# A gated scan and channel-mix layer: written-out instruction orders, a channel-first copy of x, and a native fp32 value product

## What was changed

The loops go: every engine's eight steps are written out as a list of calls, in an order of its own that mixes steps. The host also passes x with channels first (`xT`), and the gate is used in that layout, so that neither gated x nor the decay is transposed. For steps 0 and 1 the gate comes from a matmul with Wg spread over 128 columns; for the others from DVE's dot products, whose 512 results go to a row in DRAM and come back spread over all partitions. The gate times x moves from ACT to POOL, and `1 - gate` is made in SBUF, from where the scan now reads everything. The Wv product is native fp32, without high and low parts; the Wout product of steps 0 and 1 and the Wk product of step 0 are too. The output bias is added to x by an accumulating transfer instead of by a matmul. The statistics of two 256-channel tiles come from one instruction over 512 interleaved elements, without aggregation. The second norm moves from POOL to ACT, all low parts of mixed to DVE. Wout and Wv products have two banks each of their own; the transposed y, the mixed k and the r product share two, Wk has two. x has five buffers, its channel-first copy four, y and the outputs three.

```diff
-                for k in range(TILES):
-                    last = t.transpose(decay_ps[b][:, k * P:(k + 1) * P],
-                                       gate[b][:, 2, k:k + 1].to_broadcast([P, P]), ident[:, :])
...
-                        if bias:
-                            t.matmul(columns, ones[:, :], bout_parts[:, :], start=True, stop=False)
...
+            def scatter(s):
+                sp.wait_ge(s_gate_cols, s - len(WIDE_LOGITS) + 1)
...
+                sp.dma_start(gate_rows[s % 2].rearrange("(k p) -> p k", p=P), gate[s % 2][:, 1, :],
+                             allow_slow_non_contiguous=True).then_inc(s_scatter[s % 2], 16)
...
+            def spread(s):
...
+                sp.dma_start(gate_wide[s % 2][:, :], gate_rows[s % 2:s % 2 + 1, :].to_broadcast([P, GROUP])).then_inc(s_spread[s % 2], 16)
...
+            def add_bias(s):
...
+                gp.dma_start(flat(x_tok[s % X_BUFS]), flat(bias_tiles), accum_op=ALU.add).then_inc(s_biased[s % X_BUFS], 16)
...
+            def gated(s, h):
...
+                gp.tensor_tensor(gx[s % 2][:, h, :], x_chan[s % XT_BUFS][:, h, :], gate_wide[s % 2][:, :],
+                                 ALU.mult).then_inc(s_gated, 1)
...
+            def mixed_high(s, i):
...
+                    one = sc.activation(mixed_hi[:, i, :], y_bank[i][:, :], ACT.Copy)
...
+            def scan(s, n):
...
+                    last = v.tensor_tensor_scan(hidden[s % 2][:, n, :], decay_wide[s % 2][:, :], gx[s % 2][:, n, :],
+                                                hidden[s % 2][:, n, GROUP - 1:GROUP], ALU.mult, ALU.add)
...
+            def stats1(s, p):
...
+                v.bn_stats(stats[0][s % 2][:, p, :], pair_mixed(y_tok[s % ROW_BUFS], p)).then_inc(s_stats1, 1)
...
+            def mixed_low(s, i):
...
+                    one = v.tensor_tensor(mixed_lo[:, i, :], y_bank[i][:, :], mixed_hi[:, i, :].bitcast(F32), ALU.subtract)
...
+            def v_prod(s, p):
+                pe.wait_ge(s_wv, 16)
+                pe.wait_ge(s_square, upto(s, p + 1 if halved(s) else 2))
...
+                if s >= 1:
+                    pe.wait_ge(s_gate_v, upto(s - 1, p + 1))
+                for k in (2 * p, 2 * p + 1):
+                    for h in range(HALVES):
+                        last = t.matmul(v_bank[p][:, (k % 2) * C:(k % 2 + 1) * C], k_act[s % 2][:, h, k * P:(k + 1) * P], wv[:, h, :],
+                                        start=(h == 0), stop=(h == HALVES - 1))
+                last.then_inc(s_v, 1)
...
+            attn(4, 0); attn(4, 1); r_prod(2, 0); k_start(2); transpose_y(3, 0); k_prod(2, 0); k_prod(2, 1)
+            r_prod(2, 1); attn(5, 0); transpose_y(3, 1); v_prod(2, 0); v_prod(2, 1); attn(5, 1); r_prod(3, 0)
...
```

More of the change, by code:

```diff
@@ L31, with upto, halved, build @@
 EPS = 1e-5
[L32 to L51, removed]
+STEPS = 8
+FIRST, LAST = 0, STEPS - 1
+NATIVE_ATTN = (0, 1)
+WIDE_LOGITS = (0, 1)
+X_BUFS, XT_BUFS, ROW_BUFS = 5, 4, 3
+def upto(s, n=2):
+    return 2 * s + n
+def halved(s):
+    return s in (FIRST, LAST)
+def build(nc, x, xT, cols, Wg, WoutT, bout, WrT, WkT, WvT, gate_rows, out):
     B, T, C = x.shape
     HALVES = C // P
-    STEPS = B * T // GROUP
-    assert B == 2 and C == 2 * P and T % GROUP == 0 and STEPS >= 6
+    assert B == 2 and C == 2 * P and B * T == STEPS * GROUP
     x_steps = x.rearrange("b (j k p) c -> b j p k c", p=P, k=TILES)
+    xT_steps = xT.rearrange("b (h p) (j t) -> b j p h t", p=P, t=GROUP)
     out_steps = out.rearrange("b (j k p) c -> b j p k c", p=P, k=TILES)
@@ L83, in build @@
         wk_lo = sb("wk_lo", [P, HALVES, C], F32R)
[L84 to L94, removed]
+        bias = sb("bias", [P, 1, C])
+        bias_tiles = sb("bias_tiles", [P, TILES, C])
@@ L117, in build @@
[L117 to L122, removed]
+        col = sb("col", [P, 7])
+        one_minus_mu = sb("one_minus_mu", [P, 4])
+        mu, wg, bg_col = col[:, 0:4], col[:, 4:6], col[:, 6:7]
+        x_tok = [sb(f"x_tok{i}", [P, TILES, C]) for i in range(X_BUFS)]
@@ new lines, in build @@
+        x_chan = [sb(f"x_chan{i}", [P, HALVES, GROUP]) for i in range(XT_BUFS)]
+        dot_terms = [sb(f"dot_terms{b}", [P, TILES, C]) for b in range(2)]
+        gate = [sb(f"gate{b}", [P, 2, TILES]) for b in range(2)]
+        wg_row = sb("wg_row", [P, C])
+        decay_wide = [sb(f"decay_wide{b}", [P, GROUP]) for b in range(2)]
+        gate_wide = [sb(f"gate_wide{b}", [P, GROUP]) for b in range(2)]
+        gx = [sb(f"gx{b}", [P, HALVES, GROUP]) for b in range(2)]
+        hidden = [sb(f"hidden{b}", [P, HALVES, GROUP]) for b in range(2)]
@@ L144, in build @@
+        y_bank = [psum(f"y_bank{h}") for h in range(2)]
+        k_bank = [psum(f"k_bank{h}") for h in range(2)]
+        attn_bank = [psum(f"attn_bank{p}") for p in range(2)]
+        v_bank = [psum(f"v_bank{p}") for p in range(2)]
+        s_col = sem("s_col")
+        s_x = [sem(f"s_x{i}") for i in range(X_BUFS)]
+        s_xT = [sem(f"s_xT{i}") for i in range(XT_BUFS)]
+        s_xT_first = sem("s_xT_first")
         s_bout = sem("s_bout")
+        s_scatter = [sem(f"s_scatter{b}") for b in range(2)]
@@ L175, in build @@
         s_attn = sem("s_attn")
[L176 to L180, removed]
+        s_res1 = sem("s_res1")
+        s_stats1 = sem("s_stats1")
+        s_small = [sem(f"s_small{n}") for n in range(2)]
+        s_ln = [sem(f"s_ln{n}") for n in range(2)]
+        s_norm1 = sem("s_norm1")
+        s_norm1_dve = sem("s_norm1_dve")
         s_yT = sem("s_yT")
@@ L207, in build @@
[L207 to L238, removed]
@@ L246, in by_half, with tokens, tiles, by_tile @@
+        s_res2_tile = [sem(f"s_res2_tile{k}") for k in range(2)]
+        s_stats_tile = [sem(f"s_stats_tile{k}") for k in range(2)]
+        s_small_tile = [sem(f"s_small_tile{k}") for k in range(2)]
+        s_ln_tile = [sem(f"s_ln_tile{k}") for k in range(2)]
+        def tokens(p):
+            return slice(p * GROUP // 2, (p + 1) * GROUP // 2)
+        def tiles(p):
+            return slice(2 * p, 2 * p + 2)
         def by_half(bank):
             return bank[:, :].rearrange("p (h t) -> p h t", h=HALVES)
+        def by_tile(bank):
+            return bank[:, :].rearrange("p (k c) -> p k c", k=2)
@@ L306, in _, with weight_low, bias_rows, bias_first @@
             gp = nc.gpsimd
+            def weight_low(n):
+                w, w_hi, w_lo = ((wout, wout_hi, wout_lo), (wk, wk_hi, wk_lo))[n]
+                pool.wait_ge(s_high[n], 1)
+                gp.tensor_tensor(flat(w_lo), flat(w), flat(w_hi).bitcast(F32), ALU.subtract).then_inc(s_low[n], 1)
+            def bias_rows():
+                pool.wait_ge(s_bout, 16)
+                gp.tensor_copy(bias_tiles[:, :, :], bias[:, :, :].to_broadcast([P, TILES, C])).then_inc(s_bias_tiles, 1)
+            def bias_first(p):
+                pool.wait_ge(s_bout, 16)
+                pool.wait_ge(s_x[0], 16)
+                tile = x_tok[0][:, tiles(p), :]
+                gp.tensor_tensor(tile, tile, bias[:, :, :].to_broadcast([P, 2, C]), ALU.add).then_inc(s_bias_first, 1)
@@ L429, in gates @@
-            def gates(step):
-                b = step.b
-                act.wait_ge(s_dot, step.count(4))
-                if not starts(step, 2):
-                    act.wait_ge(s_decay_t, step.after(-2).count())
-                    act.wait_ge(s_gx_t, step.after(-2).count(2))
-                sc.activation(gate[b][:, 1, :], gate[b][:, 0, :], ACT.Sigmoid, bias=bg_col[:, 0:1]).then_inc(s_gate, 1)
-                act.wait_ge(s_gate, step.count())
-                sc.activation(gate[b][:, 2, :], gate[b][:, 1, :], ACT.Identity, scale=-1.0, bias=1.0).then_inc(s_one_minus, 1)
@@ L441, in gated @@
-            def gated(step):
-                b = step.b
-                for k in range(TILES):
-                    last = sc.activation(gated_x[b][:, k, :], x_tok[b][:, k, :], ACT.Copy, scale=gate[b][:, 1, k:k + 1])
-                last.then_inc(s_gx, 1)
-            def copy_decay(step):
-                b = step.b
-                act.wait_ge(s_decay_t, step.count())
-                if not starts(step, 2):
-                    act.wait_ge(s_scan, step.after(-2).count(2))
-                sc.activation(decay[b][:, :], decay_ps[b][:, :], ACT.Copy).then_inc(s_decay, 1)
@@ L492, in half_norm1 @@
-            def half_norm1(step, part, norm_1, small, s_done):
-                k = 2 * part
-                act.wait_ge(small[part], 4)
-                sc.activation(y_tok[step.b][:, k, :], z1[:, k, :], ACT.Identity, scale=norm_1[:, 2, k:k + 1],
-                              bias=norm_1[:, 3, k:k + 1]).then_inc(s_done, 1)
-            def norm1(step):
-                act.wait_ge(s_ln1, step.count(4))
-                for k in range(TILES):
-                    sc.activation(y_tok[step.b][:, k, :], z1[:, k, :], ACT.Identity, scale=norm[:, 0, 2, k:k + 1],
-                                  bias=norm[:, 0, 3, k:k + 1]).then_inc(s_y, 1)
@@ L561, in norm2 @@
-            def norm2(step):
```

(221 more changed lines are left out.)

1034 lines of the change are left out of this document (391 added, 643 removed).

## The program it belongs to

```python
g = sigmoid(x @ Wg[0] + bg[0])                 # one gate per token
h[t] = (1 - g[t]) * h[t-1] + g[t] * x[t]       # a scan along the sequence
x = layernorm(x + h @ Wout.T + bout)           # over channels, no scale, no shift
xp = x shifted by one token (zeros first)
xr = mu_r * x + (1 - mu_r) * xp
xk = mu_k * x + (1 - mu_k) * xp
out = sigmoid(xr @ W_r.T) * (square(relu(xk @ W_k.T)) @ W_v.T)
x = layernorm(x + out)
```

## The kernel as it stood

| | |
|---|---|
| runs | 158.62, 160.38, 157.33 us |
| span of the profiled execution | 156.3 us |
| mean granted TensorE clock | 0.941 |
| PE busy | 134.1 us (86%) |
| DVE busy | 134.9 us (86%) |
| ACT busy | 112.9 us (72%) |
| POOL busy | 103.9 us (66%) |
| chain that ended last | DVE 39%, PE 30%, ACT 10%, issue 8%, POOL 7%, DMA 4% |
| DMA | 9.70 MB, mean 62 GB/s |

### One profiled run, no edit

The page is one execution under the profiler, slowest core; times in us unless marked ns, Lnnn a source line. Parts: engine busy times, 40 slices in busy tenths (PEclk is TensorE's granted clock), DMA queues, the critical chain, the costliest instruction groups (busy, mean ns, idle before and its releaser), DMA issues.

```text
span 156.3 us, 2820 instructions
## 1 busy us (share of the span) xinstructions
PE 134.1 (86%) x862; PEld 122.4 (78%) x862; DVE 134.9 (86%) x333; ACT 112.9 (72%) x235; POOL 103.9 (66%) x157
## 2 busy tenths in 40 slices
PE   6379788993999999999969999999994999899900
PEld 6369688893998999789949997899783998799800
DVE  1199999999389999999999999999999388999961
ACT  3065458898188979798949997989897175999171
POOL 2023381337009799989985999799964859386980
PEclk9955999999599999999999999999999599999995
DMA  3680040040000300330034003400300030003007
GB/s 61 228 281 2 0 132 6 2 136 0 4 0 0 134 0 6 137 132 2 0 134 134 0 0 134 134 0 0 134 4 0 0 136 0 0 4 134 0 5 263
DMA packets 10014, 9.70 MB, mean 62 GB/s; under 512 B 658, under 2 KB 10004, under 8 KB 10004
## 3 DMA queue, kind: packets, MB, share of 16 engines
q1 hardware_dynamic: 9568, 9.44, 18.0%
q10 hardware_dynamic: 436, 0.14, 0.7%
HBM read 5.38 MB, written 4.19 MB: 61 GB/s over the span
## 4 chain that ended last, share of the span: by engine, by line
DVE 39%; PE 30%; ACT 10%; issue 8%; POOL 7%; DMA 4%; POOLq 0%; DVEq 0%; ACTq 0%
PE pair_k_v L980 15%; DVE k_lo L725 7%; DVE hidden L680 6%; DVE mixed L730 6%; DVE stats L690 5%; ACT shifted L474 5%; DMA bg_col<-bg 4%; DVE z L720 4%; DVE mixed_lo L737 3%; DVE dot_terms L664 3%; PE pair_yT_r L1003 3%; ACT mixed_hi L480 2%; PE pair_yT_r L963 2%; PE pair_yT_r L1079 2%; POOL z L366 2%
## 5 line engine op out<-in xcount | busy, mean ns | idle before, releaser
L474 ACT ACTIVATE shifted<-pair_yT_r,one_minus_mu 128x512 f32<-128x512 f32 x28 | 17.0, 691 | 11.6 <-PE pair_yT_r L1003 11.6
L963 PE MATMUL pair_yT_r<-wr,mixed 128*128 128x256 f32 x112 | 25.3, 379 | 0.0
L963 PEld LDWEIGHTS pair_yT_r<-wr,mixed 128*128 128x128 f32 x112 | 20.8, 190 | 2.6
L730 DVE SCALAR_TENSOR_TENSOR mixed<-pair_yT_r,mu,shifted 128x512 f32<-128x512 f32 x28 | 19.3, 745 | 2.6 <-ACT shifted L474 2.3
L690 DVE BATCH_NORM_STATS2 stats<-z 128x6 f32<-128x256 f32 x60 | 21.3, 408 | 0.1
L366 POOL TENSOR_TENSOR z<-rv,y_tok 128x512 f32<-128x512 f32 x14 | 20.4, 1473 | 1.2 <-DVE rv L752 1.2
L664 DVE CUSTOM_DVE_ANT_0 dot_terms<-x_tok,wg_rows 128x256 f32<-128x256 f32 x32 | 14.3, 486 | 6.0 <-DMA bg_col<-bg 6.0
L980 PE MATMUL pair_k_v<-wv_hi,k_lo 128*128 128x256 f32 x64 | 14.6, 313 | 4.8 <-DVE k_lo L725 4.6
L318 POOL TENSOR_TENSOR mixed_lo<-mixed,mixed_hi 128x512 fp32r<-128x512 f32 x7 | 9.1, 1299 | 14.0 <-ACT mixed_hi L480 14.0
L330 POOL TENSOR_TENSOR hidden_lo<-hidden,hidden_hi 128x512 fp32r<-128x512 f32 x12 | 17.9, 1514 | 0.4 <-ACT hidden_hi L490 0.3
L680 DVE TENSOR_TENSOR_SCAN hidden<-decay,hidden,pair_gx_attn 128x512 f32<-128x512 f32 x14 | 17.1, 1263 | 0.0
(11 more groups left out here) (125 smaller groups left out, 379.9 us busy)
## 6 DMA issues: line engine op xcount, KB each, us to landing
x_tok<-x SPq DMA_DIRECT2D x7, 512.0 KB, 3.6
out<-out_tok SPq DMA_DIRECT2D x7, 512.0 KB, 2.9
x_tok<-x SPq DMA_DIRECT2D x2, 256.0 KB, 6.0
out<-out_last SPq DMA_DIRECT2D x2, 256.0 KB, 2.7
wout<-WoutT SPq DMA_DIRECT2D x1, 256.0 KB, 7.0
wk<-WkT SPq DMA_DIRECT2D x1, 256.0 KB, 8.2
wv<-WvT SPq DMA_DIRECT2D x1, 256.0 KB, 7.8
wr<-WrT SPq DMA_DIRECT2D x1, 256.0 KB, 7.9
```

The lines of the kernel that those rows point to most:

```text
L474: last = sc.activation(w[:, n, h, 1:GROUP + 1], banks[h][:, :], ACT.Copy, scale=one_minus_mu[:, n, h:h + 1])
L730: v.scalar_tensor_tensor(out=mixed[:, n, h, :], in0=pair_yT_r[h][:, :], scalar=mu[:, n, h:h + 1], in1=shifted[step.b][:, n, h, 0:GROUP], o ...
L963: last = t.matmul(banks[h][:, (k % 2) * C:(k % 2 + 1) * C], lhs[:, c, k * P:(k + 1) * P], w[:, c, :], start=(c == 0), stop=(c == HALVES - 1))
```

## Timing with the edit

The changed kernel takes 192.33 us (190.46 to 194.84, four runs) against 159.13 us before (157.33 to 160.38, four runs): 1.21 times as long, 95% interval 1.195 to 1.220.

The account below looks back on a forecast made before the run. The prediction took DVE and PE to bound the old kernel and all four engines to need about 13 us a step after: 104 us for eight steps plus some 26 for filling, draining and waits make 130 us, range 121 to 144.

Parts of the forecast that it names:

- filling, draining and waits between four equally loaded in-order engines: Whole span: some 26 us on top of 104 us for eight steps of about 13 us.
- PE at 92 us: TensorE's busy time over the whole kernel, forecast to fall from 134 to about 92 us.
- the Wv product: On TensorE, 5.4 us a step when split; native it should cost the r product's 3.6, saving about 14 us.
- The transposes and the bias: On TensorE: transposes of gated x and decay save some 15 us, bias matmuls and two native Wout products 12 more.
- the named risk: On DVE: scans reading only SBUF slow as a subtraction did beside POOL; 20 us more, kernel about 143 us.
- DVE at 101 us: DVE's busy time over the whole kernel, forecast to fall from 135 to about 101 us.
- the savings that it names: On DVE: split of k 13.2 us, every aggregation, paired statistics about 4, eight fewer gate dots 4.
- the statistics of two tiles in one instruction: On DVE: one instruction for two tiles instead of 408 ns each, saving about 4 us.
- The aggregations and the split of k: Work that leaves DVE: the split of k, 13.2 us, and every aggregation, given no size of its own.
- a forecast 103: ACT's busy time in us after it swaps gated x and k_hi for norm2.
- what the prediction names: On POOL: norm2 (13.5 us) leaves and gated x comes, for about 104 us busy.
- The rival that TensorE would run at the lower clock for most of the span: PE, less busy, clocks lower: its 92 us become about 150, the kernel 165 us; slower had chance 0.03.

## Afterwards

### Why the prediction was wrong

**The main cause.** The prediction added up busy times of four engines to 104 us and put 26 more for "filling, draining and waits between four equally loaded in-order engines". That step failed: the gate's way through DRAM, a chain from an engine to the queue to DRAM and back, stood in it at nothing, though the diff showed both transfers, and it cost some 30 of the 33 us lost. For each of six steps, 512 gates are written to DRAM as single 4-byte values and read back spread over the partitions. The write landed in 8.6 us with the queues nearly idle and in 9.5 in the median; with the same 2 KB written in 16-byte pieces it landed in 1.4 us at the same place, and the kernel took 161.0 us and not 192.3. With the way left out altogether it took 160.3, which is still 1.5% longer than before the change. So nearly all of the way's cost hangs on the size of the pieces. The Trainium skill, "DMA: Bandwidth & Descriptors", section "Rules for kernel authors", says that a last dimension that isn't contiguous is turned into one descriptor for each element and should be rearranged; the traces agree, with 17500 packets against 15196 in the run with 16-byte pieces, 384 fewer for each of the six writes.

**How 9 us became a wait.** A slow write need not cost anything. Here each step's gate was asked for late: ACT made the sigmoid of step 4 after the decay of step 3, which waits for step 3's gate, and SyncE issued the write behind a load that waits for step 3's product. For steps 4, 6 and 7 one gate's way began only when the last had ended. With only the order of those calls changed, so that gates are made and written sooner, and the write as slow as ever, the kernel took 171.6 us. Without the way's cost the forecast of 130 us would still have been 30 us short; the rest lies in what it took TensorE and DVE to need.

**TensorE's work was taken some 35 us too low.** The prediction put PE at 92 us. With the gate's way and the bias transfers left out PE is still busy 127.9 us, and fully so for 31 us on end. The largest mis-sized term is the Wv product: three groups of about 15 us were added up to 43 us, of which the native product was to save 14. But the groups of the split product alternate every two matmuls and overlap in the trace, so their busy times don't add. The timeline of the kernel before gives the stretch itself (start us, us):

```profile
65.11 0.60 PE L928 MATMUL decay_ps<-ident,gate 128*128 128x128 f32 x4
65.54 1.04 PE L940 MATMUL pair_gx_attn<-ident,gated_x 128*128 128x128 f32 x8
66.42 3.62 PE L963 MATMUL pair_yT_r<-wr,mixed 128*128 128x256 f32 x16
69.68 0.58 PE L980 MATMUL pair_k_v<-wv_lo,k_hi 128*128 128x256 f32 x2
...
72.80 0.40 PE L980 MATMUL pair_k_v<-wv_hi,k_lo 128*128 128x256 f32 x2
73.03 1.04 PE L1003 MATMUL pair_yT_r<-ident,y_tok 128*128 128x128 f32 x8
```

The split Wv product of a step took 3.35 us from its start to the next work (69.68 to 73.03), not 5.4. After the change half a step's native product stands so:

```profile
145.11 1.89 PE L834 MATMUL v_bank<-wv,k_act 128*128 128x256 f32 x8
146.84 0.47 PE L756 MATMUL attn_bank<-wout_lo,hidden_hi 128*128 128x256 f32 x2
```

That is 1.73 us, 3.46 a step: nothing saved. Two split matmuls start 0.24 us apart, so one takes 0.12; four native ones, which the trace lists as eight, take 1.73, so one takes 0.43, and three split products are no dearer than one native product. The Trainium skill, "FP8 and Floating Point Precision", section "TensorE Precision Notes", has true fp32 take four passes through the array; the ratio 3.6 here is near it. The transposes and the bias were oversized by the same overlap. From start to start the transposes of gated x and the decay took 1.31 us a step (65.11 to 66.42) and the bias matmuls 0.56, some 15 us in eight steps; the prediction took 27 off for these and two native Wout products, and by the prices above a native product saves nothing.

**DVE: the named risk came, and more.** The prediction put DVE at 101 us, though the savings that it names, with 6.3 us for the aggregations, lead to some 107; DVE was busy 127.9. It gave 143 us for the kernel if the scans, now reading only SBUF, slowed by 20 us. They did, from 19.9 us in all to 39.1. The larger group of them before the change, with one operand in PSUM:

```profile
L680 DVE TENSOR_TENSOR_SCAN hidden<-decay,hidden,pair_gx_attn 128x512 f32<-128x512 f32 x14 | 17.1, 1263 | 0.0
```

None of these took over 1282 ns; after the change the same size took 2217 on average. The dot products, which it had at their old price, slowed too, from 486 to 629 ns. And the statistics of two tiles in one instruction, put at 4 us less, saved 0.7: the old rows of 408 ns overlap as TensorE's do, and four of them took 1.39 us. With the gate's way out, DVE was busy for all 33 us from 42 to 75 us; leaving out POOL's low parts of hidden as well took 9 us off DVE and 8 off the kernel, though part of that may be the shorter way to the Wout product. The Trainium skill, "SBUF — State Buffer", section "SBUF: two separate sides", says that a DVE instruction with two SBUF inputs and a GpSimd instruction that reads SBUF lock each other out of a shared pair of ports for the whole of the one that starts first. The trace agrees where no bias transfer is issued: beside a row of GpSimd work without a gap a dot product of 0.41 us took at most 1.50. With bias transfers it lasted up to 5.94, through four GpSimd instructions behind such an issue, which is longer than that rule gives.

**The bias transfers cost what the prediction had free.** Without these seven transfers, which add the bias to x, the changed kernel took 177.8 us, and without them and the gate's way 151.3 against 160.3. They don't slow the gate's write (median 9.4 us without them). The rows point to DVE: with the gate's way out, leaving them out took 9.0 us off DVE's busy time and 9.0 off the kernel, and DVE's five longest holds before had begun while POOL issued one or within 0.5 us after. DVE had no wait for a late x there; in the changed kernel it had one, of 6.7 us. No run moved the issues alone, so that they are the cause is not shown.

**What was right.** The aggregations and the split of k did leave DVE, and ACT came to 100.9 us for a forecast 103. POOL's 104.5 for 104 is partly luck: besides what the prediction names, low parts of k and mixed (15.5 us) left POOL and bias work (10.7 us) came. The rival that TensorE would run at the lower clock for most of the span didn't come: the mean was 0.877, with 0.74 to 0.81 in stretches in which PE was busy 55 to 80%.

### What to carry to other kernels

A transfer through DRAM inside a step belongs into the sum as a way of its own: issue, pieces, landing, and which earlier result it waits for; count the contiguous bytes of each piece, not the total. Take an engine's price of a stage from start to start in the timeline, since busy times of instructions that follow closely overlap and can't be added. When operands move from PSUM to SBUF, ask which other engine reads SBUF, or issues transfers, in that stretch.

### What the runs showed of the hardware

- A write of 2 KB from SBUF to DRAM landed in 8.6 us as 512 pieces of 4 bytes and in 1.4 us as 128 pieces of 16, both in a quiet stretch (DMA share 0.05 and 0.13).
- A native fp32 matmul (128 x 128 by 256 columns) took 0.43 us from start to start, an fp32r one 0.12, both at a granted clock of 1.00, the 2.4 GHz level.
- A DVE dot product with both inputs in SBUF took 0.41 us with GpSimd idle and at most 1.50 beside GpSimd's work on SBUF in a kernel without accumulating transfers; where GpSimd issued such a transfer and then ran four subtractions and products without a gap it took 5.94.
